# A state-space kernel with a 2,048-token sequence: five chunks of 256, 512, 512, 512 and 256 tokens in place of four of 512, and another order of the first chunk's preparation

**Profile.** One profiled execution on the slowest core, in us unless ns is written; L12 is line 12 of the kernel. 1 busy time (PEld: TensorE's weight loads), 2 busy tenths in 40 slices (PEclk: granted clock), 3 DMA queues, 4 the chain that ended last, 5 costly groups with the idle time before them and its releaser, 6 DMA issues. The chain is left out here.

```text
span 1701.2 us, 21720 instructions
## 1 busy us (share of the span) xinstructions
PE 1365.9 (80%) x7405; PEld 779.6 (46%) x7405; DVE 1036.8 (61%) x1509; ACT 808.3 (48%) x1117; POOL 587.8 (35%) x462
## 2 busy tenths in 40 slices
PE   4267687888877888873899998989719999999997
PEld 2022132243224324462434344333218888888886
DVE  2378996988798897138362733622555545555446
ACT  3567557756673552210485764867512222222221
POOL 3277786668676555020000000000022323333233
PEclk8676578998897899886999998999859999999998
DMA  4143432433243331000000000000033122321121
GB/s 166 51 141 107 158 130 82 141 119 106 91 151 110 109 129 61 0 20 0 2 1 2 2 2 3 1 2 2 5 100 114 63 87 91 90 84 62 59 63 56
DMA packets 67341, 117.56 MB, mean 69 GB/s; under 512 B 7584, under 2 KB 17056, under 8 KB 67232
## 3 DMA queue, kind: packets, MB, share of 16 engines
q1 hardware_dynamic: 67232, 116.19, 20.6%
HBM read 109.61 MB, written 6.55 MB: 68 GB/s over the span
## 5 line engine op out<-in xcount | busy, mean ns | idle before, releaser
L1048 ACT ACTIVATE probs<-banks 128x1024 f32<-128x1024 f32 (+3 forms) x320 | 269.0, 894 | 151.3 <-PE banks L1362 99.2
L225 POOL TENSOR_TENSOR h<-h,c_rep 128x1024 f32<-128x1024 f32 x128 | 302.3, 2362 | 65.1 <-DVE h L541 57.4
L541 DVE TENSOR_TENSOR_SCAN h<-decay,h_last,banks 128x512 f32<-128x512 f32 x256 | 324.6, 1268 | 0.0
L305 ACT ACTIVATE decay<-decay,a_rep 128x512 f32<-128x512 f32 x256 | 177.5, 717 | 122.0 <-DMA decay<-step_sizes 121.3
L531 DVE TENSOR_TENSOR banks<-banks,b_rep 128x512 f32<-128x512 f32 x256 | 173.6, 679 | 93.3 <-PE banks L701 93.3
L1570 POOL TENSOR_TENSOR h_lo<-e_hid,h_hi 128x512 fp32r<-128x512 f32 x96 | 124.1, 1292 | 283.7 <-ACT h_hi L1594 283.7
L1586 ACT ACTIVATE silu<-banks 128x512 f32<-128x512 f32 x96 | 57.4, 598 | 311.7 <-PE banks L1703 311.7
L1359 PE MATMUL banks<-qT,kT 128*128 128x512 bf16 (+3 forms) x640 | 167.9, 361 | 33.6 <-issue 20.1
L1622 DVE TENSOR_TENSOR gu<-silu,banks 128x512 f32<-128x512 f32 x96 | 66.1, 688 | 188.5 <-PE banks L1703 187.5
L1015 POOL TENSOR_TENSOR a_rstd<-a_var,half 128x4 f32<-128x4 f32 x4 | 4.1, 1017 | 470.3 <-DVE a_var L1204 470.3
L701 PE MATMUL banks<-du_hi,pick 32*128 32x512 f32 x256 | 73.9, 579 | 109.7 <-DVE h L541 87.9
(11 more groups left out here) (229 smaller groups left out, 2368.1 us busy)
## 6 DMA issues: line engine op xcount, KB each, us to landing
decay<-step_sizes SPq DMA_DIRECT2D x256, 256.0 KB
c_ring<-routing_weights SPq DMA_DIRECT2D x64, 192.0 KB, 2.8
c_ring<-routing_weights SPq DMA_DIRECT2D x64, 128.0 KB, 2.9
gu_raw<-in_gu_wT_dram SPq DMA_DIRECT2D x8, 768.0 KB, 4.5
step_sizes<-v SPq DMA_DIRECT2D x4, 1024.0 KB, 4.9
c_ring<-routing_weights SPq DMA_DIRECT2D x64, 64.0 KB, 2.4
down_raw<-in_down_wT_dram SPq DMA_DIRECT2D x8, 384.0 KB, 5.2
x_tok<-in_x_dram SPq DMA_DIRECT2D x4, 512.0 KB, 7.8
```

What stands on the lines that cost most here:

```text
L225: pool.tensor_tensor(h[:, Q % HELD, j:j + 2, :], h[:, Q % HELD, j:j + 2, :], c_rep[:, c % 2:c % 2 + 1, :].broadcast_to([P, 2, CHUNK]), ALU ...
L305: act.activation(decay[:, K % DECAYS, :], decay[:, K % DECAYS, :], ACT.Exp, scale=a_rep[:, column(K)]).then_inc(s_exp, 1)
L541: dve.tensor_tensor_scan(h[:, Q % HELD, j, :], decay[:, K % DECAYS, :], banks[:, U + K % 4, :], h_last[:, column(K)], ALU.mult, ALU.add).t ...
L1048: act.activation(probs[:, u % RING, 2 * hp:2 * hp + 2, off:], banks[:, 2 * (w % 2):2 * (w % 2) + 2, off:], ACT.Exp).then_inc(s_exp, 1)
```

**Old kernel.**

| | before |
|---|---|
| time, median of 3 runs | 1706.15 us (1701.97 to 1707.42) |
| the profiled execution's own time | 1702.97 us |
| its span in the trace | 1701.2 us |
| mean granted TensorE clock | 0.888 of full speed |
| first layer (state-space and feed-forward), 0 to 748 us: busy PE / DVE / ACT / POOL | 548.75 / 546.42 / 409.23 / 436.77 us |
| attention, 748 to 1150 us: the same | 332.77 / 203.88 / 232.21 / 9.04 us |
| experts, 1150 us to the end: the same | 484.39 / 286.50 / 166.83 / 141.95 us |
| first scan starts | 82.83 us |

**Reference program.**

```python
x = L0_attn_x
x = _layernorm(x + _L0_attn_ref(x, ...), axis=-1)   # state-space block, below
x = _layernorm(x + _L0_ffn_ref(x, ...), axis=-1)    # W1, W3, silu, Hadamard transform, W2
x = _layernorm(x + _L1_attn_ref(x, ...), axis=-1)   # 16 heads, 256 tokens per sequence
x = _layernorm(x + _L1_ffn_ref(x, ...), axis=-1)    # 32 experts

def _L0_attn_ref(x, norm_w, in_proj_w, conv_w, conv_b, x_proj_w, dt_w, dt_b, A_log, D_param, out_proj_w):
    xn = x * rsqrt(mean(x * x) + EPS) * norm_w
    x_inner, z = split(einsum('bld,ed->ble', xn, in_proj_w), 2)        # 512 channels each
    xc = silu(causal depthwise convolution of x_inner, 4 taps, + conv_b)
    x_ssm = einsum('bld,ed->ble', xc, x_proj_w)
    dt = softplus(x_ssm[..., -1:] * dt_w[:, 0] + dt_b)
    B_p, C_p = x_ssm[..., :16], x_ssm[..., 16:32]
    A = -exp(A_log)
    def step(h, (dt_t, B_t, C_t, u_t)):
        h = exp(dt_t[..., None] * A) * h + (dt_t * u_t)[..., None] * B_t[:, None, :]
        return h, sum(h * C_t[:, None, :], axis=-1) + D_param * u_t
    y = scan of step over the 2,048 tokens, u = xc
    return einsum('ble,de->bld', y * silu(z), out_proj_w) + x
```

**Modification.** The sequence is cut into chunks of 256, 512, 512, 512 and 256 tokens: five turns of 64 groups instead of four. All operations of a chunk work on its width; the slots of a turn stay as they are. In the first chunk's preparation the convolution is split by channel slices: GpSimd adds the taps of slices 0 and 2 (`first_taps`, with products from ScalarE), VectorE does slices 1 and 3 in one instruction per tap (`first_conv`); both stand ahead of the mean squares and roots of the later tokens. The step sizes of slice 0 are made and stored first (`first_steps(0, 1)`, `store_steps(0, 0, 1)`), and the rest of the slices after them; step times input of slice 0 is written to `cv` and waits for no store. In later chunks the step sizes are finished in four instructions, one a slot, instead of one. Buffers keep their size.

```diff
+    WIDTHS = (256, 512, 512, 512, 256)
+    CHUNKS = len(WIDTHS)
+    WIDEST = max(WIDTHS)
+    FIRST = [sum(WIDTHS[:k]) // P for k in range(CHUNKS + 1)]
...
+        def du_of(S):
+            w = WIDTHS[S // EK]
+            return v[:, S % EK, 0:w] if S else cv[:, 0, 0:w]
...
-                def store_steps(k):
-                    sp.wait_ge(s_dt, k + 1)
-                    sp.dma_start(rows_of(steps_d)[:, :, k * CHUNK:(k + 1) * CHUNK], v[:]).then_inc(s_dtd, 16)
+                def store_steps(k, first=0, end=EK):
+                    sp.wait_ge(s_dt, k * EK + end)
+                    sp.dma_start(rows_of(steps_d)[:, first:end, FIRST[k] * P:FIRST[k + 1] * P], v[:, first:end, 0:WIDTHS[k]]).then_inc(s_dtd, 16)
...
                 def load_steps(K):
-                    if K % GROUPS_A == 0:
-                        sp.wait_ge(s_dtd, 16 * (K // GROUPS_A + 1))
+                    if K == PER_SLICE:
+                        sp.wait_ge(s_dtd, 32)
+                    elif K % GROUPS_A == 0 and K:
+                        sp.wait_ge(s_dtd, 16 * (K // GROUPS_A + 2))
                     if K >= DECAYS:
                         sp.wait_ge(s_scan, K - DECAYS + 1)
-                    load_rows(steps_d, decay[:, K % DECAYS, :], K).then_inc(s_dtr[K % DECAYS], 16)
-
-                store_steps(0)
+                    load_rows(steps_d, decay[:, K % DECAYS, 0:WIDTHS[K // GROUPS_A]], K).then_inc(s_dtr[K % DECAYS], 16)
+
+                store_steps(0, 0, 1)
+                sp.wait_ge(s_dtd, 16)
                 for K in range(ALL):
                     k, at = K // GROUPS_A, K % GROUPS_A
+                    if K == DECAYS:
+                        store_steps(0, 1, EK)
                     if k + 1 < CHUNKS and at == 50:
                         store_steps(k + 1)
                     load_steps(K)
...
-                    pool.tensor_tensor(h[:, Q % HELD, j:j + 2, :], h[:, Q % HELD, j:j + 2, :], c_rep[:, c % 2:c % 2 + 1, :].broadcast_to([P, 2, CHUNK]), ALU.mult).then_inc(s_gated, 1)
+                    w = WIDTHS[c]
+                    pool.tensor_tensor(h[:, Q % HELD, j:j + 2, 0:w], h[:, Q % HELD, j:j + 2, 0:w], c_rep[:, c % 2:c % 2 + 1, 0:w].broadcast_to([P, 2, w]), ALU.mult).then_inc(s_gated, 1)
...
                 def step_times_u(S):
                     c, s = S // EK, S % EK
-                    pool.wait_ge(s_dt, c + 1)
-                    pool.wait_ge(s_xc, (c + 1) * EK)
-                    pool.wait_ge(s_dtd, 16 * (c + 1))
-                    pool.tensor_tensor(v[:, s, :], v[:, s, :], xc[:, c % 2, s, :], ALU.mult).then_inc(s_du, 1)
+                    pool.wait_ge(s_dt, S + 1)
+                    pool.wait_ge(s_xc, S + 1)
+                    if S:
+                        pool.wait_ge(s_dtd, 16 * (c + 2))
+                    pool.tensor_tensor(du_of(S), v[:, s, 0:WIDTHS[c]], xc[:, c % 2, s, 0:WIDTHS[c]], ALU.mult).then_inc(s_du, 1)
...
+                def first_taps(n):
+                    e = 2 * (n // 3)
+                    pool.wait_ge(s_cv0, e + 1)
+                    pool.wait_ge(s_tap, 2 * n + 2)
+                    if n:
+                        pool.wait_ge(s_conv, 2 * n)
+                    w = WIDTHS[0]
+                    pool.tensor_tensor(cv[:, e, 0:w], cv[:, e, 0:w], taps[:, n % 2, 0:w], ALU.add).then_inc(s_conv, 2)
...
                 mean_roots(0)
+                for n in range(2 * (TAPS - 1)):
+                    first_taps(n)
                 mean_roots(1)
-                for e in range(EK):
-                    for tap in range(TAPS - 1):
-                        add_tap(0, e, tap)
-                for s in range(EK):
+                step_times_u(0)
+                rest_of_du(0)
+                for s in range(1, EK):
                     step_times_u(s)
-                    if s == 0:
-                        rest_of_du(0)
...
+                def first_products(n):
+                    e, tap = 2 * (n // 3), n % 3
+                    act.wait_ge(s_cv0, e + 1)
+                    if n >= 2:
+                        act.wait_ge(s_conv, 2 * n - 2)
+                    act.activation(taps[:, n % 2, 0:WIDTHS[0]], x_hist[:, e, tap:tap + WIDTHS[0]], ACT.Copy, scale=conv[:, e, tap:tap + 1]).then_inc(s_tap, 2)
...
+                def first_steps(first, end):
+                    w = WIDTHS[0]
+                    n = 3 if first else 0
+                    act.wait_ge(s_repp, 2)
+                    for e in range(first, end):
+                        i = act.activation(v[:, e, 0:w], banks[:, PRE, 0:w], ACT.Identity, scale=vecs[:, 1, e:e + 1], bias=vecs[:, 2, e:e + 1])
+                    i.then_inc(s_v if first else s_soft, 1)
+                    if first:
+                        act.wait_ge(s_v, 1)
+                    else:
+                        act.wait_ge(s_soft, 1)
+                    act.wait_ge(s_xc, EK)
+                    act.activation(cv[:, first:end, 0:w], v[:, first:end, 0:w], ACT.Abs).then_inc(s_soft, 1)
+                    act.wait_ge(s_soft, n + 2)
+                    act.activation(cv[:, first:end, 0:w], cv[:, first:end, 0:w], ACT.Exp, scale=-1.0).then_inc(s_soft, 1)
+                    act.wait_ge(s_soft, n + 3)
+                    act.activation(cv[:, first:end, 0:w], cv[:, first:end, 0:w], ACT.Ln, bias=1.0).then_inc(s_soft, 1)
...
                     history(0, e, WORK + e % 2)
-                    for tap in range(TAPS - 1):
-                        tap_products(0, e, tap)
+                    if e == 1:
+                        first_products(0)
+                        first_products(1)
+                for n in range(2, 2 * (TAPS - 1)):
+                    first_products(n)
                 keep_history(0)
                 for e in range(EK):
                     inner(0, e)
                 take_rows(0)
                 take_b(0)
                 take_c(0)
-                steps(0)
-                for n in range(3):
-                    softplus(0, n)
+                first_steps(0, 1)
+                first_steps(1, EK)
...
-                    dve.tensor_tensor_scan(h[:, Q % HELD, j, :], decay[:, K % DECAYS, :], banks[:, U + K % 4, :], h_last[:, column(K)], ALU.mult, ALU.add).then_inc(s_scan, 1)
+                    w = WIDTHS[c]
+                    dve.tensor_tensor_scan(h[:, Q % HELD, j, 0:w], decay[:, K % DECAYS, 0:w], banks[:, U + K % 4, 0:w], h_last[:, column(K)], ALU.mult, ALU.add).then_inc(s_scan, 1)
...
-                def step_sizes(k):
-                    dve.wait_ge(s_soft, k * 3 + 3)
-                    dve.scalar_tensor_tensor(v[:], v[:], 0.0, cv[:], ALU.max, ALU.add).then_inc(s_dt, 1)
+                    w = WIDTHS[k]
+                    dve.tensor_tensor(rows_lo[0:ROWS, 0:w], banks[0:ROWS, PRE, 0:w], rows_hi[0:ROWS, 0:w].bitcast(F32), ALU.subtract).then_inc(s_rows, 1)
+
+                def step_sizes(S):
+                    k, s = S // EK, S % EK
+                    dve.wait_ge(s_soft, 3 * k + 7 if S else 4)
+                    w = WIDTHS[k]
+                    dve.scalar_tensor_tensor(v[:, s, 0:w], v[:, s, 0:w], 0.0, cv[:, s, 0:w], ALU.max, ALU.add).then_inc(s_dt, 1)
+
+                def first_conv(e, tap):
+                    n = e // 2 * (TAPS - 1) + tap
+                    dve.wait_ge(s_cv0, e + 1)
+                    if tap:
+                        dve.wait_ge(s_first, n)
+                    w = WIDTHS[0]
+                    dve.scalar_tensor_tensor(cv[:, e, 0:w], x_hist[:, e, tap:tap + w], conv[:, e, tap:tap + 1], cv[:, e, 0:w], ALU.mult, ALU.add).then_inc(s_first, 1)
...
+                for e in (1, 3):
+                    for tap in range(TAPS - 1):
+                        first_conv(e, tap)
                 dve.wait_ge(s_load, 16 * len(late_loads))
-                mean_squares(CT, TILES)
+                mean_squares(FIRST[1], TILES)
...
-                step_sizes(0)
+                for s in range(EK):
+                    step_sizes(s)
...
-                        if pre and u == 42:
-                            step_sizes(c + 1)
+                        if pre and 42 <= u < 42 + EK:
+                            step_sizes((c + 1) * EK + u - 42)
...
                 def output(k, j):
+                    if j >= tiles_in(k):
+                        return
                     for e in range(EK):
                         i = pe.matmul(banks[:, WORK + j // 2, (j % 2) * D:(j % 2) * D + D], z_silu[:, e, j * P:(j + 1) * P], out_wT[:, e, :], start=(e == 0), stop=(e == EK - 1))
-                    if j == CT - 1:
+                    if j == tiles_in(k) - 1:
                         i.then_inc(s_op, 1)
...
-                for j in range(CT):
+                for j in range(tiles_in(k)):
                     output(k, j)
```

(53 more changed lines are left out.)

128 lines of the change are left out of this document (74 added, 54 removed).

**Predicted.** Per-turn engine work plus stalls, including the 512-token neighbours' work, was taken to bound the short turns. Preparation -25, turns +37 and tail -30 sum to -18 us, giving 1688 us, range 1662 to 1712.

**After the run.** Run time went up by 3.0%.

The changed kernel takes 1755.45 us (median, 1752.38 to 1760.64) against 1704.47 us of the kernel before: ratio 1.0305, 95% interval 1.0289 to 1.032. It is 51 us slower, outside the forecast range of 1662 to 1712.

A forecast was written before the change was run, and what follows sets the result against it.

The forecast's parts named there:

- The preparation: Before the first scan: B, C and step rows near 40 us, first scan near 58 instead of 82.83; -25 us.
- The tail: The 67 us after 681, 51 of them TensorE's, work on half the tokens; small fixed steps stay; -30 us.
- The turns: Turns of 64 scans: three of 512 tokens remain, two of 256 replace one of 149 us; together +37 us.
- The turns of 512 tokens: Three turns of 512 tokens remain in the scan loop, at 149 us each.
- The two short turns: First and last turn, 256 tokens, each with a 512-token neighbour's work: 86 and 100 us, neither falling to 75.
- the 62 forecast for the first: First turn: VectorE's 129.6 us lose half of the scans and products of 64 groups, 62 us.
- the old stall: The old turn's 20 us between 130 busy and 149; some were expected to remain in the first short turn.
- The strongest way to slower: In-order engines meet neighbour's waits at half spacing: short turns about 120 us each, +91, 1742 us; slower overall 0.16.

**Why the prediction was wrong.**

**Main cause.** The forecast was 1688 us, 18 less than before; the kernel took 1755.5, 51 more. The change makes the turns of 64 scans 106 us longer in all, which outweighs 54 us saved at both ends. Two parts of it do that. Cutting the sequence into five chunks costs 35.5 us net, shown by putting four chunks of 512 back: 1691.3 us instead of 1726.8, with the step sizes made in one slot in both. In place of four turns of 139 to 157 us there are three of 153 to 155 and two of 97 and 106, 76.9 us more in all, and the narrower chunks at both ends give back only about 41 of them, 11 before the first scan and 29 behind the last. Spreading the later chunks' step sizes over four slots costs 28.6 us, shown by putting them back into one slot: 1726.8 us instead of 1755.5. The reordered first preparation alone gains 12.5 us: with four chunks of 512 and the step sizes in one slot the kernel takes 1691.3 us against 1703.8 of the kernel before.

**The preparation: right.** Forecast was a first scan at 58 us and the B, C and step rows near 40; measured 58.45 and 39.73. The convolution's additions no longer waited for the roots of the later tokens (the first began at 17.05 us instead of 29.67), and the Hadamard stages on VectorE did become the next bound: the rows' instruction ran right behind them, without a pause. Some 13 us of the 24 come from the reordering (70 us with chunks of 512), the other 11 to 12 from the width.

**The tail: right.** Forecast -30 us, measured -29.3: from the start of the last scan to the attention's first DMA 46.6 us instead of 75.9.

**The turns: wrong, +106 instead of +37.** The step of the forecast that failed is its +37 for the turns: three of 512 tokens at 149 us and two short ones at 86 and 100 in place of four at 149. Three errors make up the 69 us, and a fourth point says where the third comes from.

1. *The split of the step sizes over four slots was not priced*, 29.5 us of the turns (695.9 us, and 666.4 with them in one slot). The diff looked neutral: four instructions of a quarter each. But the store waits for the last of them. With one instruction a slot, in the turn looked at, it was issued 12.4 us after the first one began instead of 3.2 us, and three things wait for it in program order: the DMA queue holds the next decay loads behind the store, ScalarE then waits up to 12.3 us for such a load with the feed-forward layer's silu behind it, and GpSimd waits for the store before it may overwrite the step sizes. With one slot again, ScalarE's longest such wait was 5.4 us and GpSimd's was gone. The middle turns took 157 to 168 us with the split and 153 to 155 without it.
2. *The turns of 512 tokens were taken at 149 us each*, by cutting the old turns at equal lengths. Cut at the first scan of each turn, they took 139.1, 154.0, 157.2 and 139.2: the outer ones carry only a preparation or only a feed-forward layer, the middle ones both. The change turns two middle turns into three. With the step sizes in one slot these took 463.4 us, 16.4 more than 3 x 149; and the old four took 589.5, 6.5 less than 4 x 149.
3. *The two short turns were forecast at 186 us, 86 and 100.* They took 203.0 with the step sizes in one slot, 97.4 and 105.6 (208.3 in the changed kernel), and half of two outer turns would be 139. VectorE, which does the scans, shows the makeup of the first: it was busy 119.5 us of 139.1 and is busy 69.0 of 101.4, so its busy time fell to 58%, but its idle time rose from 19.6 to 32.5 us. In the last turn it is 125.8 busy and 14.6 idle before, 75.2 and 32.3 after. The busy time fell by 50.6 us in each, not by the 62 forecast for the first: on half the columns a scan costs 0.736 us and not half of 1.269, and the product with B 0.41 and not half of 0.68. The idle time is mostly the wait for the fill, the spread of step times input on TensorE (22.9 and 27.5 us), which stands there in program order behind woven matmuls.
4. *The forecast let the busiest engine set each short turn* (GpSimd 74 us in the first, TensorE 86 in the last; measured 70.3 and 94.0) and added part of the old stall. In the first turn that reading fails. No engine was busy for more than 70.3 of the 101.4 us, and with 11 us of GpSimd's work taken out, by computing the neighbour's older convolution taps on 64 columns, the turn fell by 2.4 us only. In its two large gaps VectorE waited 8.79 and 6.76 us for a fill that stood behind woven matmuls, which themselves waited 5.6 and 4.2 us for ScalarE. In the last turn the trace bears it out, with a larger size: TensorE was busy for 94.0 of the 107.5 us, and during 31.9 of VectorE's 32.3 idle us. With the neighbour's gate and up projections on 64 columns TensorE's busy time fell by 6.8 us and the turn by 6.7; that fits, but other engines had less to do too and the granted clock was lower, so it is no proof. With neighbours of 256 tokens, which makes the neighbour's steps shorter on every engine, the first and the last turn fell by 14.7 and 14.8 us, and VectorE's idle time by 12.5 and 10.3 of them. So the neighbour's width is shown to keep both short turns long. That it does so by waits from engine to engine in the first and mostly by TensorE's load in the last is read from the trace.

Items 1 to 3 add up: 29.5 + 16.4 + 6.5 + 17.0 = 69.4 us; item 4 is the reason of the last term. The strongest way to slower that was named, both short turns at about 120 us because in-order engines meet the neighbour's waits, has the mechanism that the trace shows in the first turn but not in the last, and too large a size for both (101 and 107 us). It misses the split, which is over two fifths of what the turns lost beyond the forecast.

The Trainium skill, PSUM — Partial Sum Buffer, section "Engine vs sequencer instructions", says that the queues of ScalarE, VectorE and GpSimd are strictly first in, first out, and that matmuls start and complete in program order. The trace agrees: in the first turn a fill stood behind a projection that waited 5.55 us, and VectorE was idle 8.79 us.

**Left open.** Which of the neighbour's steps sets each gap in the first turn isn't shown, and the runs with 256-token neighbours and with thin ones were made once each. Moving the slots of the woven work for a short turn wasn't tried.

**What to carry to other kernels.**

Price a pipelined loop by the kind of turn: here a turn with both weaves costs 155 us and one with a single weave 139, and an extra turn is paid at the dearer price, while a turn of half the tokens takes 70 to 77% of a full one. Halving a turn's own work doesn't shorten what is woven into it, neither its load on an engine nor its waits in program order, so look at idle time and busy time separately before scaling a stage, and at what the engine that is waited for does meanwhile. When one instruction is split over several slots, look for who waits for the last piece: here a store, and behind it, in the same queue, loads that had nothing to do with it.

**What the runs showed of the hardware that was not expected.**

A step-size instruction of 512 columns on VectorE, with two inputs in SBUF, took 0.67 us beside no gating and 2.72 us when GpSimd's gating of 2.35 us had begun 0.17 us before it: it ended 0.54 us after the gating did. The Trainium skill, SBUF — State Buffer, section "SBUF: two separate sides", states that such a VectorE instruction and a GpSimd one that reads SBUF exclude each other for a whole instruction, and that whichever starts first holds the port. The trace agrees with it, and it is one more way in which the split over four slots lost time: each piece had a new chance to meet a gating. In the changed kernel's third turn three of the four pieces did, and together they took 5.7 us; with the four in one slot only the first did, and they took 3.6.

Loading the decay rows of the short turns in pieces of half the length made 76,613 DMA packets instead of 67,341, with the same bytes. Their time was 20.7% of the 16 engines' span after 20.6%; as the span grew, that is about 363 us instead of 350. The shorter pieces aren't shown to be the reason: with four chunks of 512 tokens and all else of the change kept, there were 67,357 packets and the share was 21.0%, about 360 us.
